# Loads of a kernel's second stage moved ahead of the boundary between its two stages, with smaller memsets

**Trace summary.** One profiled execution on the slowest core, in us unless ns is written; L12 is line 12 of the kernel. 1 busy time (PEld: TensorE's weight loads), 2 busy tenths in 40 slices (PEclk: granted clock), 3 DMA queues, 4 the chain that ended last, 5 costly groups with the idle time before them and its releaser, 6 DMA issues.

```text
span 4819.4 us, 153868 instructions
## 1 busy us (share of the span) xinstructions
PE 4087.5 (85%) x60260; PEld 2123.1 (44%) x60260; DVE 3990.3 (83%) x7132; ACT 2994.8 (62%) x4240; POOL 3489.3 (72%) x1655
## 2 busy tenths in 40 slices
PE   3666666666655999999999999999999999999997
PEld 1222333223322455555555555555555555555554
DVE  6999999999973788888888888888888888888884
ACT  5999999999982455545554555555555455554552
POOL 4999899999984666667666676666666676666762
PEclk9755555555556999999999999999999999999998
DMA  0000000000003445544445444454454444454443
GB/s 14 3 6 5 10 5 9 5 10 5 3 7 81 101 105 118 118 113 102 111 113 123 109 107 111 118 122 103 103 118 119 113 102 110 118 127 101 107 111 102
DMA packets 230497, 381.82 MB, mean 79 GB/s; under 512 B 38112, under 2 KB 59232, under 8 KB 229728
## 3 DMA queue, kind: packets, MB, share of 16 engines
q1 hardware_dynamic: 229856, 372.57, 32.9%
HBM read 51.57 MB, written 18.61 MB: 15 GB/s over the span
## 4 chain that ended last, share of the span: by engine, by line
PE 47%; issue 5%; DVE 5%; POOL 4%; SPq 3%; DMA 3%; ACT 2%; DVEq 0%; POOLq 0%
PE pb L1396 11%; PE pb L1454 7%; PE pb L1414 6%; PE pb L1437 6%; PE pb L1401 5%; PE pb L1465 3%; PE pb L1448 3%; SPq L1230 3%; PE pb L1477 3%; POOL sqs L1822 3%; DMA qkn<-nf 3%; ACT sq L1674 2%; DVE nf L1957 2%; PE pb L1424 1%; DVE m L1934 1%
## 5 line engine op out<-in xcount | busy, mean ns | idle before, releaser
L734 POOL TENSOR_TENSOR W<-W 128x1280 f32<-128x1280 f32 x416 | 955.5, 2321 | 141.3 <-ACT W L585 139.8
L1822 POOL TENSOR_TENSOR sqs<-sq 128x1024 f32<-128x1024 f32 x192 | 469.3, 2444 | 763.6 <-ACT sq L1674 763.6
L585 ACT ACTIVATE W<-S,lam 128x512 f32<-128x512 f32 (+3 forms) x2048 | 952.3, 554 | 84.0 <-DVE lam L878 72.6
L1826 POOL TENSOR_TENSOR m<-m 128x1024 f32<-128x1024 f32 x384 | 947.3, 2483 | 18.9 <-DVE m L1934 17.4
L849 DVE BATCH_NORM_STATS2 stats<-W 128x6 f32<-128x512 f32 (+3 forms) x2048 | 832.5, 479 | 57.6 <-POOL W L734 56.5
L1396 PE MATMUL pb<-xs,wg 128*128 128x512 f32 x1536 | 733.9, 606 | 14.9 <-DMA xs<-hist 14.5
L1933 DVE TENSOR_TENSOR m<-pb,tab 128x1024 f32<-128x1024 f32 x384 | 467.0, 1216 | 132.9 <-ACT sq L1674 119.9
L1674 ACT ACTIVATE sq<-pb 128x1024 f32<-128x1024 f32 x384 | 393.4, 1025 | 280.0 <-PE pb L1396 279.5
L1957 DVE SCALAR_TENSOR_TENSOR nf<-rn,m 128x1024 f32<-128x1024 f32 x384 | 513.9, 1358 | 53.7 <-POOL m L1826 46.4
L1679 ACT ACTIVATE lnn<-pb,cst 128x1024 f32<-128x1024 f32 x192 | 212.6, 1107 | 496.2 <-PE pb L1401 496.1
L1837 POOL TENSOR_TENSOR pr<-pr,rsum 128x1024 f32<-128x1024 f32 x192 | 365.5, 1904 | 181.1 <-DVE rsum L1970 181.1
(11 more groups left out here) (123 smaller groups left out, 7380.8 us busy)
## 6 DMA issues: line engine op xcount, KB each, us to landing
qkn<-nf SPq DMA_DIRECT2D x1536, 128.0 KB, 2.4
vr<-v SPq DMA_DIRECT2D x96, 768.0 KB, 5.9
vr<-v SPq DMA_DIRECT2D x96, 192.0 KB, 5.5
xr<-hist SPq DMA_DIRECT2D x48, 256.0 KB, 4.8
hist<-xo SPq DMA_DIRECT2D x47, 256.0 KB, 4.9
wg<-wqkv SPq DMA_DIRECT2D x24, 384.0 KB, 3.4
xs<-hist SPq DMA_DIRECT2D x48, 128.0 KB
vr<-v SPq DMA_DIRECT2D x96, 64.0 KB, 6.4
```

The costliest lines, as they stand in the source:

```text
L585: ins = nc.scalar.activation(W[:, p, h, c], S[:, j % 2, h, c], ACT.Abs_reciprocal_sqrt, bias=lam[:, j, i:i + 1])
L734: nc.gpsimd.tensor_tensor(W[:, p, h, :], W[:, p, h, :], W[:, p, h, :], ALU.mult).then_inc(s_wp[p], 1)
L1822: nc.gpsimd.tensor_tensor(sqs[:, :, :], sq[:, :, 0, :], sq[:, :, 1, :], ALU.add).then_inc(s_sqs, 1)
L1826: nc.gpsimd.tensor_tensor(m1[:, which, :, :], m1[:, which, :, :], m2[:, which, ::-1, :], ALU.add)\
```

**Starting point.**

| what | value |
|---|---|
| time, median of 3 runs | 4825.4 us (4816.96 to 4829.28) |
| the profiled execution's own time | 4821.14 us |
| its span | 4819.4 us |
| granted TensorE clock, mean of the span | 0.861 |
| busy share PE / DVE / POOL / ACT | 85% / 83% / 72% / 62% |
| first memset of the second stage starts | 1480.15 us |
| first matmul of the second stage starts | 1491.36 us |

**Task.**

```python
x = x + stieltjes_attention_block(layernorm(x), Wqkv, Wo)   # causal, 4 Newton steps on lam
h = layernorm(x)
for i in range(6):
    h = attn_layer(shift_tokens(h), Wqkv[i], q_scale[i], k_scale[i], Wo[i]) + h
    h = ffn_layer(shift_tokens(h), g[i], b[i], W1[i], b1[i], W2[i], b2[i]) + h
return x + h
# shift_tokens: the upper 64 features of each token are those of the token before it
# attn_layer: q, k l2-normed, scaled, rotated; softmax over a window of 32 and the one before it
```

**Patch.** A class `Early` allots, ahead of both stages, one tile of 20,480 columns (the size of the first stage's `W`) and `houtT`. The first stage uses that tile as `W`; the second stage uses parts of it as `wg`, `xs`, `vecq`, `rope`, `ident`, `wmask`, `ones4`, `avg`, `tab`, `sq`, `m1`, `m2` and `nf`. The first stage's SyncE, ahead of its last two bodies, waits until the last statistics over `W` are made and the first seven stores of `hist` have landed, and issues the first loads of the second stage. Its end no longer waits for the eighth store of `hist`, which counts on `x_out` now. The memsets of the second stage cover column 0 of `xm`, the first 32 columns of each part of `qkn`, and, in an instruction that waits for the ones before it, rows 64 to 127 of column 0 of `xs`. The engines of the second stage wait for `cleared` at 2.

```diff
+class Early:
+    def __init__(self, nc, ctx):
+        self.tile = ctx.enter_context(nc.sbuf_tensor("early", [P, ITERS * QUAD * ROW], F32))
+        self.houtT = ctx.enter_context(nc.sbuf_tensor("houtT", [P, SEQ], F32))
+        self.wg = self.part("p (g c) -> p g c", NG * NWQ, g=NG)
+        self.xs = self.part(None, SEQ + 1)
...
@@ stage1
-        W = sb("W", [P, ITERS, QUAD, ROW])
+        W = early.tile[:, :].rearrange("p (i h r) -> p i h r", i=ITERS, h=QUAD)
...
             def store_h(r):
                 sp.wait_ge(s_to, of(r, 1, 2))
                 sp.sem_inc(held["sp"], 1)
+                done = early.x_out if isinstance(r, int) and r == BATCH - 1 else hist_out
...
+            def load_early():
+                for p in range(ITERS):
+                    sp.wait_ge(s_stat[p], at(QUADS - 1, QUAD - 1, QUAD))
+                sp.wait_ge(hist_out, 16 * BATCH)
+                sp.dma_start(early.xs[0:64, 0:SEQ], hist[0][0:64, :]).then_inc(early.xs_in, 16)
+                sp.dma_start(early.xs[64:P, 1:SEQ], hist[0][64:P, 0:SEQ - 1]).then_inc(early.xs_in, 16)
+                for g in range(NG):
+                    sp.dma_start(early.wg[:, g, :], wqkv[0][:, g * NWQ:(g + 1) * NWQ]).then_inc(early.wg_in[g], 16)
+                sp.dma_start(early.vecq[:, :], vecd[0][:, 9:13]).then_inc(early.vecq_in, 16)
+                sp.dma_start(early.rope[:, :, :], consts[:, C_RO:NCONST].rearrange("p (r n) -> p r n", r=4))\
+                  .then_inc(early.const_in, 16)
+                for dst, c in ((early.ident, C_ID), (early.wmask, C_WM), (early.ones4, C_BO), (early.avg, C_AV)):
+                    sp.dma_start(dst[:, :], consts[:, c:c + dst.shape[1]]).then_inc(early.const_in, 16)
...
             body(BATCH - 1)
+            load_early()
             body(BATCH)
             body(BATCH + 1)
             sp.wait_ge(x1_out, 16 * BATCH + 16)
-            sp.wait_ge(hist_out, 16 * BATCH + 16)
+            sp.wait_ge(hist_out, 16 * BATCH)
@@ stage2, SyncE: the loads of constants are gone; load_tables, load_projections and load_xs return at once for step 0
-            sp.wait_ge(cleared, 1)
+            sp.wait_ge(cleared, 2)
@@ stage2, GpSimd (the other engines wait for cleared at 2 too)
-            for t in (xm[:, :], xs[:, :], qkn[:, :, :, :, :]):
+            for t in (xm[:, 0:1], qkn[:, :, :, :, 0:WIN]):
                 nc.gpsimd.memset(t, 0.0)
...
             ins.then_inc(cleared, 1)
+            pool.wait_ge(cleared, 1)
+            nc.gpsimd.memset(xs[64:P, 0:1], 0.0).then_inc(cleared, 1)
...
-            pool.wait_ge(cleared, 1)
+            pool.wait_ge(cleared, 2)
```

More of the change, by code:

```diff
@@ L83, with sem, part, stage1 @@
 NSTEP = (1, 7, 7, 7, 8)
-def stage1(nc, x, consts, w1qk, w1vo, x1d, hist):
+class Early:
+    def __init__(self, nc, ctx):
+        self.tile = ctx.enter_context(nc.sbuf_tensor("early", [P, ITERS * QUAD * ROW], F32))
+        self.houtT = ctx.enter_context(nc.sbuf_tensor("houtT", [P, SEQ], F32))
+        self.used = 0
+        self.wg = self.part("p (g c) -> p g c", NG * NWQ, g=NG)
+        self.xs = self.part(None, SEQ + 1)
+        self.vecq = self.part(None, 4)
+        self.rope = self.part("p (r n) -> p r n", 4 * SEQ, r=4)
+        self.ident = self.part(None, P)
+        self.wmask = self.part(None, SEQ)
+        self.ones4 = self.part(None, P)
+        self.avg = self.part(None, P)
+        self.tab = self.part("p (a b c n) -> p a b c n", 8 * SEQ, a=2, b=2, c=2)
+        self.sq, self.m1, self.m2, self.nf = (self.part("p (a b n) -> p a b n", 4 * SEQ, a=2, b=2) for _ in range(4))
+        def sem(name):
+            return ctx.enter_context(nc.semaphore(name))
+        self.const_in = sem("const_in2")
+        self.wg_in = [sem(f"wg_in{g}") for g in range(NG)]
+        self.vecq_in = sem("vecq_in")
+        self.xs_in = sem("xs_in")
+        self.x_out = sem("x_out")
+    def part(self, form, n, **sizes):
+        t = self.tile[:, self.used:self.used + n]
+        self.used += n
+        return t.rearrange(form, **sizes) if form else t
+def stage1(nc, x, consts, w1qk, w1vo, x1d, hist, early, wqkv, vecd):
     with ExitStack() as ctx:
@@ L109, in stage1 @@
         hT = sb("hT", [P, SEQ])
-        houtT = sb("houtT", [P, SEQ])
+        houtT = early.houtT
         qT = sb("qT", [P, NQ, SEQ])
@@ L279, in store_h @@
                 sp.sem_inc(held["sp"], 1)
-                sp.dma_start(hist[bass.ds(r, 1)].rearrange("a p n -> (a p) n"), houtT[:, :]).then_inc(hist_out, 16)
+                done = early.x_out if isinstance(r, int) and r == BATCH - 1 else hist_out
+                sp.dma_start(hist[bass.ds(r, 1)].rearrange("a p n -> (a p) n"), houtT[:, :]).then_inc(done, 16)
+            def load_early():
[11 more added lines that the diff above has]
+                    sp.dma_start(dst[:, :], consts[:, c:c + dst.shape[1]]).then_inc(early.const_in, 16)
             def body(b):
@@ L987, in _, with stage2 @@
             body(BATCH)
-def stage2(nc, consts, wqkv, wod, w1d, w2d, vecd, hist, x1d, out):
+def stage2(nc, consts, wqkv, wod, w1d, w2d, vecd, hist, x1d, out, early):
     with ExitStack() as ctx:
@@ L996, in sem @@
             return ctx.enter_context(nc.semaphore(name))
-        wg = sb("wg", [P, NG, NWQ])
+        wg = early.wg
         wo = sb("wo", [P, INNER // P, P])
@@ L1002, in stage2 @@
         vec = sb("vec", [P, NVEC])
[L1003 to L1010, removed]
+        vecq = early.vecq
+        ident = early.ident
+        wmask = early.wmask
+        ones4 = early.ones4
+        avg = early.avg
+        rope = early.rope
+        tab = early.tab
+        xs = early.xs
         xr = sb("xr", [P, SEQ])
         xm = sb("xm", [P, SEQ + 1])
-        sq = sb("sq", [P, 2, 2, SEQ])
+        sq = early.sq
         sqs = sb("sqs", [P, 2, SEQ])
-        m1 = sb("m1", [P, 2, 2, SEQ])
-        m2 = sb("m2", [P, 2, 2, SEQ])
+        m1 = early.m1
+        m2 = early.m2
         lnn = sb("lnn", [P, 2, SEQ])
         rn = sb("rn", [P, 2, SEQ])
-        nf = sb("nf", [P, 2, 2, SEQ])
+        nf = early.nf
         qkn = sb("qkn", [P, 2, 2, 2, WIN + SEQ])
@@ L1040, in stage2 @@
         pb = ctx.enter_context(nc.psum_tensor("pb", [P, 8, SEQ], F32))
-        const_in = sem("const_in2")
+        const_in = early.const_in
         cleared = sem("cleared2")
-        wg_in = [sem(f"wg_in{g}") for g in range(NG)]
+        wg_in = early.wg_in
         wo_in = sem("wo_in")
@@ L1048, in stage2 @@
         vec_in = sem("vec_in")
-        vecq_in = sem("vecq_in")
-        xs_in = sem("xs_in")
+        vecq_in = early.vecq_in
+        xs_in = early.xs_in
         xr_in = sem("xr_in")
-        x_out = sem("x_out")
+        x_out = early.x_out
         q_in = [sem("q_in0"), sem("q_in1")]
@@ L1160, in _, with is_first @@
         def _(sp):
-            for dst, c in ((ident, C_ID), (wmask, C_WM), (ones4, C_BO), (avg, C_AV)):
-                sp.dma_start(dst[:, :], consts[:, c:c + dst.shape[1]]).then_inc(const_in, 16)
-            sp.dma_start(rope[:, :, :], consts[:, C_RO:NCONST].rearrange("p (r n) -> p r n", r=4)).then_inc(const_in, 16)
-            sp.wait_ge(cleared, 1)
+            sp.wait_ge(cleared, 2)
+            def is_first(i):
+                return isinstance(i, int) and i == 0
             def load_tables(l):
+                if is_first(l):
+                    return
                 sp.wait_ge(s_tab, l * 8 + 8)
@@ L1172, in load_projections @@
             def load_projections(n, l, first, pair):
+                if is_first(n):
+                    return
                 for g in pair:
@@ L1656, in _ @@
             pe.wait_ge(const_in, 80)
-            pe.wait_ge(cleared, 1)
+            pe.wait_ge(cleared, 2)
             for b in range(3):
@@ L1804, in body @@
                     gelu(b - 1)
-            act.wait_ge(cleared, 1)
+            act.wait_ge(cleared, 2)
             for b in range(3):
@@ L1903, in _ @@
                 pool.sem_inc(s, 1)
-            for s, n in ((s_tab, 8), (q_in[0], 256), (q_in[1], 256), (vr_in[0], 48), (vr_in[1], 48), (x_out, 16 * BATCH)):
+            for s, n in ((s_tab, 8), (q_in[0], 256), (q_in[1], 256), (vr_in[0], 48), (vr_in[1], 48), (x_out, 16 * (BATCH - 1))):
                 pool.sem_inc(s, n)
-            pool.wait_ge(cleared, 1)
+            pool.wait_ge(cleared, 2)
             for b in range(3):
@@ L2119, in body @@
                     row_max(b, 2)
-            dve.wait_ge(cleared, 1)
+            dve.wait_ge(cleared, 2)
             dve.wait_ge(const_in, 80)
@@ L2211 @@
     hist = nc.dram_tensor("hist", (HIST, P, SEQ), F32, kind="Internal").ap()
-    stage1(nc, t["x"], t["consts"], t["w1qk"], t["w1vo"], x1d, hist)
-    stage2(nc, t["consts"], t["wqkv"], t["wod"], t["w1d"], t["w2d"], t["vecd"], hist, x1d, out)
+    with ExitStack() as ctx:
+        early = Early(nc, ctx)
+        stage1(nc, t["x"], t["consts"], t["w1qk"], t["w1vo"], x1d, hist, early, t["wqkv"], t["vecd"])
```

(1 more changed line is left out.)

**After the run.** Run time stayed within half a per cent, down by 0.3%.

| what | before | with the change |
|---|---|---|
| time, median of 20 runs each | 4821.1 us (4810.98 to 4829.28) | 4806.3 us (4793.76 to 4817.04) |
| ratio to before, 95% interval | | 0.997 (0.9963 to 0.9977) |
| profiled execution's own time, span | 4821.14, 4819.4 us | 4804.87, 4803.1 us |
| granted clock, mean of the span | 0.861 | 0.864 |

The medians differ by 14.8 us, 0.31%; the interval of the ratio, times 4821.1, is 11.1 to 17.8 us (0.23% to 0.37%). The median of before over 20 runs lies 4.3 us under that of the first three.

A forecast was written before the change was run, and what follows sets the result against it. The prediction took the chain at the stage boundary, where no engine has work, as the bound: 1.6 us (store), 3.8 (memsets) and 6.2 (loads) sum to 11.6, so 4825.4 - 11.6 = 4813.8 us, range 4804 to 4823.

The forecast's parts named there:

- The chain in the gap: store, switch, memsets, loads.: Boundary between the stages: all in TensorE's 14.46 us idle gap is one chain, ending when the last half of xs lands.
- Not waiting for the last store brings 1.6 us.: End of the first stage: SyncE is done with hist's last store at 1477.97 us, so the switch comes about 1.6 us sooner.
- Small memsets bring 3.8 us.: GpSimd at the second stage's start: 4.8 us from first memset to SyncE's go shrink to an estimated 1.0 us.
- The prediction named the row of increments, at 4.8 us: Semaphore starting values follow the memsets and take some 4.8 us; ScalarE needs its own only when a projection is done.
- Loads off the path bring 6.2 us.: Second stage's first loads: 6.4 us from SyncE's go to the first matmul shrink to a semaphore hop of about 0.2 us.
- The sum, 11.6 us.: Gains from store, memsets and loads together: 11.6 us, putting the second stage's first matmul near 1479.8 us.
- The whole gain reaches the end, and nothing more, so 0.24%, short of 0.3%.: Later work hangs on the first matmuls and the 48 steps stay the same: 4813.8 us; within 0.3% had chance 0.66.
- The way to the other side, 0.6 us lost in each of 48 steps by the tiles' new addresses.: Strongest way to a slower kernel: the new layout costs each step 0.6 us, giving 4843 us; slower had chance 0.06.

**Why the prediction was right, and which term it mis-sized.**

The changed kernel took 4806.3 us against 4821.1 us (ratio 0.997, 0.9963 to 0.9977). The main cause is that the second stage starts 12.0 us sooner: its first matmul starts 2.42 us behind the first stage's last copy in place of 14.42 us. On a second chip the change with its start held back to 14.12 us by more memsets took 4813.0 us, the change itself 4799.9 us and the kernel before 4818.3 us: 13.1 us for 11.7 us of start.

- *The chain in the gap: store, switch, memsets, loads.* Right. The gap ended with the landing of the first input `xs`; now it ends with a memset of 0.09 us.
- *Not waiting for the last store brings 1.6 us.* Right: the first memset came 3.21 - 1.54 = 1.67 us sooner, and with the wait put back alone it stood at 3.20 us again. In the time (ratio 0.9968 with the wait on one chip; 0.9970 and 0.9956 without it on others) 1.7 us can't be seen.
- *Small memsets bring 3.8 us.* The size was nearly right within the whole change: from the first memset to the release of the engines that wait for it 0.65 us passed in place of 4.82, so 4.2 us, and with `xm` and `qkn` cleared whole the first matmul came 3.85 us later. What was not seen is that this term stands only beside the early loads. With the memsets cut alone the first matmul did not come sooner (14.80 us behind the copy) and the ratio was 0.9998: the load of `vecq`, ahead of all others behind the memsets, waits for a semaphore's starting value that GpSimd sets behind 48 increments of 0.08 us each. The prediction named the row of increments, at 4.8 us, and took it only for ScalarE's start; it did not see that it also bound SyncE.
- *Loads off the path bring 6.2 us.* Right: from release to first matmul 0.23 us in place of 6.39, so 6.16 us. Issued ahead of the first stage's last two bodies, the loads held nothing back: the last copy of the first stage started at 1476.21 us, and at 1476.94 us before.
- *The sum, 11.6 us.* 12.0 us were measured in the trace: 1.67, 4.17 and 6.16.
- *The whole gain reaches the end, and nothing more, so 0.24%, short of 0.3%.* The whole gain did reach the end; "nothing more" is the mis-sized term, as far as the times can tell. The medians moved by 14.8 us, 0.31%, just past the 0.3% that the forecast stayed short of; the interval, 11.1 to 17.8 us, still holds the 12.0 us. On that second chip the gain was 0.44% (0.28% to 0.61%), 13.5 to 29.4 us, and with the early loads but a late start 0.11% (0.02% to 0.21%) of it stayed, some 5 us. In all five comparisons of kernels with early loads the ratio gives more than the start moved, by 2.5 to 9 us. The shared tile alone gave 1.0002 (0.9993 to 1.0011) and the small memsets alone 0.9998 (0.9988 to 1.0007): neither shows a gain, but intervals this wide don't exclude one of a few us. That the rest comes from the loads being early is thus likely and not shown, and by which wait is open: the first two steps take 138 to 150 us from one execution to the next, and no wait for a transfer is seen in them. Forecast was 4813.8 us from a median of three runs. Of the 7.5 us to the measured 4806.3, 4.3 us are the median of before itself, which was 4821.1 over 20 runs, 0.4 us are the start, and 2.8 us are this rest.
- *The way to the other side, 0.6 us lost in each of 48 steps by the tiles' new addresses.* It did not come: ratio 1.0002 (0.9993 to 1.0011) with the tiles alone, against the 1.006 of such a loss.

The tail of the profiled pair warns against reading a single profile to the microsecond. Their spans differ by 16.3 us, and 2.6 us of that are one group of six matmuls in the last feed-forward part, of the kernel before and with the change:

```profile
4803.71 5.31 PE L1465 MATMUL pb<-xn,w 128*85 128x512 f32 x6
```

```profile
4790.03 2.74 PE L1521 MATMUL pb<-xn,w 128*85 128x512 f32 x6
```

The same instructions ran at 1.2 GHz in one (granted clock 0.51 over this group) and at 2.4 GHz in the other (1.00), though in both TensorE had done the same ahead of it, groups of four small matmuls with 0.78 us of idle time between them. The two groups as stretches:

```profile
4803.71:4809.02 5.31, 5.31 (x7) 1.61 (x6) 1.44 (x2) 0.00 (x0) 0.00 (x0) 0.51 0.68 193
```

```profile
4790.03:4792.77 2.74, 2.73 (x8) 0.91 (x6) 1.44 (x2) 0.00 (x0) 0.00 (x0) 1.00 0.75 223
```

**What to carry to other kernels.**

Where every engine is idle between two stages, as here, about each microsecond taken out of the chain between them comes off the whole time; look for loads that only need a buffer which the first stage has done with, and let both stages share it. Two things that run side by side in such a gap, here a memset and a row of semaphore increments, hide each other: cutting the memset alone brought nothing here, so find out for each link what would end the wait next. Price such a gap in the trace from a fixed point just ahead of it, and ask the times only whether the sum arrives: pieces of 2 to 4 us in 4800 us were clear in the trace and not in a few timed rounds.

**What the runs showed of the hardware.**

GpSimd's semaphore increments took 0.08 us each and went on while its memset of 3.73 us was still running: in the kernel before they were issued up to 1484.66 us, and that memset ran from 1481.07 to 1484.80 us.

The first two steps of the second stage took 149.75, 138.24, 149.51, 145.50 and 141.85 us for the same work in five profiles, at a granted clock of 0.86, 0.90, 0.87, 0.87 and 0.89; the engine has gaps there, and other parts of it stood at 1.2 GHz from one execution to the next (from 1491 to 1530 us the changed kernel's two profiles have a granted clock of 0.82 and 0.74, from 1610 to 1645 us 0.90 and 1.00). The Trainium skill, TensorE: Matmul & The Clock Gate, Part 1, says that the point at which the clock rises differs between runs of one kernel; the changed kernel's own two profiles agree with that, whose first eight matmuls of the second stage took 6.64 and 5.76 us.
